# A state-space scan loop: weighing by pairs of states, a later sum, and a new order of PSUM places

## What was changed

C is loaded and weighed for two tiles at once (1152 columns). The 10 slots become 7 pairs, 14 slots; two pairs lie in XN, whose readers (the z matmuls) are waited for. The matmul that adds a tile to y comes six steps after its scan, one at each step, where it came three steps after, with some steps doing none or two. A user of a PSUM place is given the one that is expected to come free first; a spread whose place comes free late is put behind the addition. GpSimd prepares its input products 4 tiles ahead rather than 2, and the preparation of a later image is moved within the loop.

```diff
--- before.py
+++ after.py
@@ -127,7 +127,7 @@
         GZ = big(T2)
         DT = [big(L) for _ in range(3)]
         DDIAG = big(128)
-        CT = [big(L) for _ in range(10)]
+        CT = [big(2 * L) for _ in range(5)]
         BT = [big(L) for _ in range(3)]
         DECAY = [big(L) for _ in range(3)]
         DTX = [big(L) for _ in range(2)]
@@ -135,7 +135,7 @@
         STAGE = [big(L)[64:128, :] for _ in range(3)]
         XNR = BIG[:, pos[0]:pos[0] + N]
         TMP = [big(L) for _ in range(2)]
-        MORE = [big(L) for _ in range(2)]
+        MORE = big(2 * L)
 
         pos[0] = 0
         LG, PR, S1, S2, RST, CNT = (big(NT * EX) for _ in range(6))
@@ -146,7 +146,10 @@
 
         SQ = RING[:, 0:N]
 
-        SLOT = [RING[:, i * L:(i + 1) * L] for i in range(8)] + MORE
+        SLOT_PAIR = ([RING[:, 2 * i * L:2 * (i + 1) * L] for i in range(4)] + [MORE] +
+                     [XN[:, 2 * i * L:2 * (i + 1) * L] for i in range(2)])
+        PAIRS = len(SLOT_PAIR)
+        SLOT = [t[:, i * L:(i + 1) * L] for t in SLOT_PAIR for i in range(2)]
         SLOTS = len(SLOT)
 
         AEXP, ANEG = SM[:, 0:DS], SM[:, DS:2 * DS]
@@ -157,8 +160,8 @@
 
         Y_PAIR = 3
         POOL_U = (3, 7, 11, 15)
-        V_AFTER, BC_AFTER = 1, 9
-        AHEAD = 2
+        V_AFTER, BC_AFTER = 6, 10
+        AHEAD, POOL_AHEAD = 2, 4
         PREPARED = 2
 
         def par(name):
@@ -218,7 +221,7 @@
         high_set, rest_mm, middle_set, last_mm, low_set = (sem("high_set"), sem("rest_mm"), sem("middle_set"),
                                                            sem("last_mm"), sem("low_set"))
         rows_stored = [sem(f"rows_stored{i}") for i in range(3)]
-        c_loaded = [sem(f"c_loaded{i}") for i in range(10)]
+        c_loaded = [sem(f"c_loaded{i}") for i in range(5)]
         b_loaded = [sem(f"b_loaded{i}") for i in range(3)]
         sp_step, sp_set, dt_set, dtx_set = sem("sp_step"), sem("sp_set"), sem("dt_set"), sem("dtx_set")
         b_spread, decay_set, u_dve, u_pool, scanned = (sem("b_spread"), sem("decay_set"), sem("u_dve"), sem("u_pool"),
@@ -266,23 +269,40 @@
         DVE_TILES = [n for n in range(NTILES) if n % DS not in POOL_U]
         USERS = []
         for n in range(NTILES):
-            USERS.append(("tile", n))
             if n // DS + PREPARED < B and n % DS == V_AFTER:
                 USERS.append(("v", n // DS + PREPARED))
             if n // DS + PREPARED < B and n % DS == BC_AFTER:
                 USERS.append(("bc", n // DS + PREPARED))
+            USERS.append(("tile", n))
+
+        def released(user):
+
+            kind, i = user
+            if kind == "tile":
+                return i + 1
+            return (i - PREPARED) * DS + (V_AFTER - 0.7 if kind == "v" else BC_AFTER + 2.0)
+
+        HELD, PLACES, OWNER_AHEAD = [None] * 3, {}, {}
+        for user in USERS:
+            place = min(range(3), key=lambda p: -1 if HELD[p] is None else released(HELD[p]))
+            PLACES[user], OWNER_AHEAD[user] = place, HELD[place]
+            HELD[place] = user
 
         def place_of(user):
 
-            return USERS.index(user) % 3
+            return PLACES[user]
 
         def wait_place(engine, user):
 
-            k = USERS.index(user)
-            if k < 3:
+            if OWNER_AHEAD[user] is None:
                 return
-            kind, i = USERS[k - 3]
+            kind, i = OWNER_AHEAD[user]
             engine.wait_ge({"tile": scanned, "v": v_set, "bc": low_set}[kind], i + 1)
+
+        def late(n):
+
+            owner = OWNER_AHEAD["tile", n]
+            return owner is not None and released(owner) > n - 1.6
 
         def wait_slot(engine, n):
 
@@ -469,28 +489,35 @@
                 sp.wait_ge(staged, b + 1)
                 sp.dma_start(BCD[b].rearrange("w d s t -> (w d s) t"), STAGE[b % 3]).then_inc(rows_stored[b % 3], 16)
 
-            def spread_row(dst, b, w, s, loaded):
+            def spread_rows(dst, b, w, s, count, loaded):
 
                 for d in range(2):
-                    sp.dma_start(dst[d * DI:(d + 1) * DI, :],
-                                 BCD[b, w, d, s].unsqueeze(0).to_broadcast([DI, L])).then_inc(loaded, 16)
+                    rows = BCD[b, w, d, s:s + count].rearrange("s t -> (s t)")
+                    sp.dma_start(dst[d * DI:(d + 1) * DI, :], rows.unsqueeze(0).to_broadcast([DI, count * L])).then_inc(loaded, 16)
+
+            def load_b(n):
+                m = POOL_TILES.index(n)
+                if m >= 3:
+                    sp.wait_ge(u_pool, m - 2)
+                spread_rows(BT[m % 3], n // DS, 0, n % DS, 1, b_loaded[m % 3])
+
+            def load_c(k):
+                if k >= 5:
+                    sp.wait_ge(weighted, k - 4)
+                spread_rows(CT[k % 5], 2 * k // DS, 1, 2 * k % DS, 2, c_loaded[k % 5])
 
             for b in range(PREPARED):
                 store_rows(b)
-            for n in range(NTILES):
-                b, s = n // DS, n % DS
-                if s == 0:
-                    sp.wait_ge(rows_stored[b % 3], 16 * (b // 3 + 1))
-                if n >= 10:
-                    sp.wait_ge(weighted, n - 9)
-                spread_row(CT[n % 10], b, 1, s, c_loaded[n % 10])
-                if s in POOL_U:
-                    m = POOL_TILES.index(n)
-                    if m >= 3:
-                        sp.wait_ge(u_pool, m - 2)
-                    spread_row(BT[m % 3], b, 0, s, b_loaded[m % 3])
-                if s == DS - 1 and b + PREPARED < B:
-                    store_rows(b + PREPARED)
+            for n in range(-POOL_AHEAD, NTILES):
+                m = n + POOL_AHEAD
+                if m < NTILES and m % DS == 0:
+                    sp.wait_ge(rows_stored[m // DS % 3], 16 * (m // DS // 3 + 1))
+                if m in POOL_TILES:
+                    load_b(m)
+                if n >= 0 and n % 2 == 0:
+                    load_c(n // 2)
+                if n >= 0 and n % DS == DS - 1 and n // DS + PREPARED < B:
+                    store_rows(n // DS + PREPARED)
 
             out_v = out.rearrange("(g p i) c -> p g (i c)", g=GROUPS, p=TOK)
             yt_v = YT.rearrange("p (g r) -> p g r", g=GROUPS)
@@ -539,18 +566,19 @@
                 wait_slot(pool, n)
                 nc.gpsimd.tensor_tensor(SLOT[n % SLOTS], BT[m % 3], DTX[n // DS % 2], ALU.mult).then_inc(u_pool, 1)
 
-            def weigh(n):
-                pool.wait_ge(scanned, n + 1)
-                pool.wait_ge(c_loaded[n % 10], 32 * (n // 10 + 1))
-                slot = SLOT[n % SLOTS]
-                nc.gpsimd.tensor_tensor(slot, slot, CT[n % 10], ALU.mult).then_inc(weighted, 1)
+            def weigh(k):
+
+                pool.wait_ge(scanned, 2 * k + 2)
+                pool.wait_ge(c_loaded[k % 5], 32 * (k // 5 + 1))
+                slots = SLOT_PAIR[k % PAIRS]
+                nc.gpsimd.tensor_tensor(slots, slots, CT[k % 5], ALU.mult).then_inc(weighted, 1)
 
             step_sizes(0)
-            for n in range(-AHEAD, NTILES + 1):
-                if n >= 1:
-                    weigh(n - 1)
-                if n + AHEAD in POOL_TILES:
-                    inputs_on_pool(n + AHEAD)
+            for n in range(-POOL_AHEAD, NTILES + 1):
+                if n >= 2 and n % 2 == 0:
+                    weigh(n // 2 - 1)
+                if n + POOL_AHEAD in POOL_TILES:
+                    inputs_on_pool(n + POOL_AHEAD)
                 if n >= 0 and n % DS == 9 and n // DS + 1 < B:
                     step_sizes(n // DS + 1)
 
@@ -721,16 +749,16 @@
             for n in range(-AHEAD, NTILES):
                 m = n + AHEAD
                 b = m // DS + PREPARED
-                if b < B and m % DS == BC_AFTER + 2:
-                    middle(b, place_of(("bc", b)))
-                if m < NTILES:
-                    decay(m)
-                if b < B and m % DS == V_AFTER + 1:
+                if b < B and m % DS == V_AFTER:
                     step_inputs(b, place_of(("v", b)))
                 if b < B and m % DS == BC_AFTER + 1:
                     stage_rows(b, place_of(("bc", b)))
                 if b < B and m % DS == BC_AFTER + 2:
+                    middle(b, place_of(("bc", b)))
+                if b < B and m % DS == BC_AFTER + 3:
                     low(b, place_of(("bc", b)))
+                if m < NTILES:
+                    decay(m)
                 if m // DS + 1 < B and 4 <= m % DS < 8:
                     softplus(m // DS + 1, m % DS - 4)
 
@@ -940,14 +968,15 @@
                 dve.wait_ge(z_set, 2 * (b // GROUPS + 1))
                 nc.vector.tensor_tensor(img(GZ, b), img(GZ, b), pair(Y_PAIR), ALU.mult).then_inc(gated_y, 1)
 
-            LATE = [V_AFTER + 1, BC_AFTER + 1]
             for n in range(-AHEAD, NTILES):
+                if n == 10:
+                    dve.wait_ge(z_mm, 2 * J)
                 if n >= 0:
                     scan(n)
                 for m in (n + 1, n + 2):
-                    if m in DVE_TILES and m - (1 if m % DS in LATE else 2) == n:
```

(26 more changed lines are left out.)

## The computation

```python
def step(h, inp):
    dA_t, dBx_t, C_t = inp
    h = dA_t * h + dBx_t
    y = jnp.einsum('bds,bs->bd', h, C_t)
    return (h, y)
dt = jax.nn.softplus(dt @ dt_w.T + dt_b)
dA = jnp.exp(dt[..., None] * A)
dBx = dt[..., None] * Bm[:, :, None, :] * xc[..., None]
_, ys = lax.scan(step, h0, (dA, dBx, Cm))      # time first
y = (ys + xc * D) * jax.nn.silu(z)             # then y @ out_w.T
y_fwd + flip(mamba(flip(x)))                   # both directions
```

## Baseline

| What | us |
| --- | --- |
| Time, median of 3 (lowest, highest) | 906.16 (897.13, 906.7) |
| Profiled execution: time, span | 901.04, 899.3 |
| Busy in the span: TensorE, VectorE, GpSimd, ScalarE | 708.9, 721.3, 516.2, 369.3 |
| Gate operations (L941): first and last start | 345.9, 804.7 |
| 610 to 640 us of the span, busy: TensorE, VectorE, GpSimd, ScalarE | 24.09, 28.21, 29.28, 16.02 |
| 370 to 780 us: GpSimd's waits for scans (L546) | 7.3 + 1.6 + 1.4 |
| 370 to 780 us: VectorE's waits for the spread of B (L924) | 16.8 |

### One profiled run, no edit

One profiled execution on the slowest core, in us unless ns is written; L12 is line 12 of the kernel. 1 busy time (PEld: TensorE's weight loads), 2 busy tenths in 40 slices (PEclk: granted clock), 3 DMA queues, 4 the chain that ended last, 5 costly groups with the idle time before them and its releaser, 6 DMA issues. The chain is left out here.

```text
span 899.3 us, 19137 instructions
## 1 busy us (share of the span) xinstructions
PE 708.9 (79%) x7722; PEld 442.3 (49%) x7722; DVE 721.3 (80%) x938; ACT 369.3 (41%) x585; POOL 516.2 (57%) x407
## 2 busy tenths in 40 slices
PE   7987886699877387788878878887887787787696
PEld 3554553356554154544544544454454454446363
DVE  3998887763320489999999989999999999974998
ACT  2220002156536755545555555555455554321000
POOL 5000000000010489999999999999999999970043
PEclk9999998889989799999999999999999999998799
DMA  4000000000004256666666665666667666600001
GB/s 162 5 4 4 5 4 2 3 1 1 1 1 126 74 171 210 197 187 190 212 194 188 197 203 177 189 209 196 189 189 213 187 198 205 195 30 1 0 12 41
DMA packets 55866, 102.81 MB, mean 114 GB/s; under 512 B 11169, under 2 KB 13345, under 8 KB 55777
## 3 DMA queue, kind: packets, MB, share of 16 engines
q1 hardware_dynamic: 55552, 100.73, 36.6%
q0 software_dynamic: 224, 0.85, 0.2%
HBM read 98.00 MB, written 3.54 MB: 113 GB/s over the span
## 5 line engine op out<-in xcount | busy, mean ns | idle before, releaser
L546 POOL TENSOR_TENSOR ring<-ring,big 128x576 f32<-128x576 f32 x206 | 285.1, 1406 | 13.7 <-DVE ring L936 11.8
L184 PE MATMUL banks<-ring,main_params 128*128 128x288 f32 x824 | 244.2, 426 | 4.6 <-POOL ring L546 2.8
L936 DVE TENSOR_TENSOR_SCAN ring<-big,banks 128x576 f32<-128x576 f32 x154 | 202.6, 1340 | 2.3
L184 PEld LDWEIGHTS banks<-ring,main_params 128*128 128x128 f32 x824 | 146.4, 192 | 60.0 <-POOL ring L546 15.7
L924 DVE TENSOR_TENSOR banks<-banks,big 128x576 f32<-128x576 f32 x192 | 143.0, 745 | 24.0 <-PE banks L1218 21.4
L718 ACT ACTIVATE big<-big,small 128x576 f32<-128x576 f32 x192 | 142.2, 764 | 27.3 <-DVE ring L936 21.5
L523 POOL COPY big<-normed 128x288 f32<-128x288 f32 x8 | 3.0, 429 | 244.2 <-DVE normed L422 244.2
L1217 PE MATMUL banks<-big,selectors 96*128 96x512 bf16 x192 | 74.5, 390 | 80.0 <-DVE ring L936 37.4
L356 PE MATMUL banks<-big 32*32 32x288 f32 x3712 | 96.9, 429 | 21.3 <-issue 17.2
L790 DVE SCALAR_TENSOR_TENSOR big<-big 128x288 f32<-128x288 f32 x216 | 93.6, 512 | 0.0
L718 ACT ACTIVATE banks<-big,small 128x576 f32<-128x576 f32 x64 | 47.4, 741 | 108.2 <-DVE ring L936 86.9
(11 more groups left out here) (166 smaller groups left out, 962.5 us busy)
## 6 DMA issues: line engine op xcount, KB each, us to landing
big<-bc_rows SPq DMA_DIRECT2D x640, 144.0 KB, 3.2
bc_rows<-big SPq DMA_DIRECT2D x16, 144.0 KB, 2.4
residual<-x_in SPq DMA_DIRECT2D x2, 576.0 KB, 5.8
out<-big SPq DMA_DIRECT2D x2, 512.0 KB, 3.0
main_params<-main_in SPq DMA_DIRECT2D x1, 895.0 KB, 8.7
big<-front_in POOLq DMA_DIRECT2D x1, 574.5 KB, 5.7
experts<-experts_in SPq DMA_DIRECT2D x1, 512.0 KB, 9.0
row_selectors<-rows_in POOLq DMA_DIRECT2D x1, 256.0 KB, 5.9
```

The source lines that it names most:

```text
L184: last = nc.tensor.matmul(PS[rows, 2 * p + a, 0:HALF], lhsT, rhs[:, bass.ds(at + a * HALF, HALF)], start=start, stop=stop, skip_group_chec ...
L546: nc.gpsimd.tensor_tensor(slot, slot, CT[n % 10], ALU.mult).then_inc(weighted, 1)
L936: nc.vector.tensor_tensor_scan(slot, DECAY[m % 3], place, 0.0, ALU.mult, ALU.add).then_inc(scanned, 1)
```

## On the chip

The kernel now needs 3.3% less time.

The kernel after the change takes 872.05 us (median of 4, 870.64 to 873.59) against 906.43 us: the ratio is 0.9665, with a 95% interval of 0.9622 to 0.9709. The profiled execution took 870.64 us, with a span of 868.8 us, against 901.04 us and 899.3 us before. The loop holds all of that: from VectorE's first product in it (L952 now) to the last gate operation (L969 now) it is 772.71 - 304.52 = 468.2 us, where it was 804.71 - 305.05 = 499.7 us.

The account below looks back on a forecast made before the run. The prediction took GpSimd to set the scan loop's pace, at 30.9 us per image, with VectorE close behind. Its sum was 906 - 17 (pairs) - 6 (idle time) + 1 (tail) = 884 us, range 873 to 897.

Parts of the forecast that it names:

- The term for the pairs: Scan loop: GpSimd's 8 weighings of 1152 columns instead of 16 of 576 save 1.05 us per image, 17 us total.
- The term for the idle time: Scan loop: 14 slots and the later sum remove 0.4 of GpSimd's 0.8 us idle per image, 6 us in all.
- The condition that it named: Scan loop: 6 us idle gain only if new PSUM place order shortens spread waits; otherwise VectorE limits near 30 us.
- The strongest way to a slower time: Loop: in-order TensorE holds back the spread for a late pair; VectorE loses 16 x 1.8 us; 917 us, chance slower 0.07.
- The tail: After the last scan: the last pair takes 1.2 us more than a single weighing, counted as +1 us.

## Afterwards

### Why the prediction was right, and where its terms were off

The direction and the cause were right: 884 us was forecast in a range of 873 to 897, and 872.05 us was measured. The gain was under-forecast, 22 us against 34.

**Main cause.** The scan loop's pace was set by GpSimd, which did 22 operations of 1.37 us for each image, 30.1 us, and stood idle for the remaining 0.8 us of 30.9. The change cut the work to 28.95 us by weighing two tiles, 1152 columns, in one operation (a pair), and took the idle time away. The loop now takes 28.98 us per image, without a wait of GpSimd from 370 to 740 us. With the weighings made as single operations again, and all else of the change kept, the kernel took 888.65 us. So the pairs are worth 16.6 us on top of the rest, and the rest (the later sum, the slots, the order) 16 us without them, against a kernel before of 904.64 us in that comparison. The two do not simply add up: the pairs pay only where TensorE's additions come late enough, as shown below. VectorE is now as much a limit as GpSimd: its own pace is 28.94 us per image, with pairs and, until GpSimd holds it up, without them.

**The term for the pairs was right.** It was worked out from the slope between two other sizes of operation (456 ns for 128 columns, 731 ns for 256): 2644 ns for a pair, and 17 us in all. The pair takes 2632 ns and the next operation starts 2.595 us after it, where two single weighings take 2 x 1.365 = 2.73 us; the saving was 16.6 us. At 2.15 ns a column some 0.16 us of an operation are left that do not grow with its size, and a pair pays them once. The Trainium skill ("GPSIMD Engine Reference", section 3.1) has about 2.6 cycles per element for an operation with two inputs and a clock of 1.2 GHz, which would be 2.17 ns, an estimate. The trace agrees, with 2.15 ns. The Trainium skill lists in that section a dispatch cost for each instruction too, without a figure for GpSimd; here the part that does not grow is the 0.16 us.

**The term for the idle time was the one that was mis-sized.** The prediction gave the later sum and the extra slots half of GpSimd's idle time, 0.4 us per image or 6 us. All 0.8 us went: 0.8 x 16 = 13 us of the 16 us that the change without the pairs was worth are that idle time. The half that the prediction kept back rested on no row. Although a pair has to wait for its second scan, GpSimd shows no wait for a scan from 370 to 740 us in the kernel after; the margin is small, since around 552 us and again around 581 us the second scan ends only 0.3 us before its pair starts. With 13 us in place of 6 the sum would have come to 877 us. It subtracted from the median of 906 us terms that had been read in an execution of 901.04 us; taken from that execution they give 872 us. What the slower executions of the kernel before did in addition is not shown.

**The condition that it named was met, but not by the means that it named.** It made the gain in idle time hang on shorter waits of VectorE for the spread of B, and expected these from the new order of PSUM places. The waits did go, from 16.8 us between 370 and 740 us to none. But with the places handed out strictly in turn, and all else of the change kept, they are 2.2 us and the kernel took 872.67 us: picking the place that comes free first is worth nothing here. What the gain hangs on is the later sum. With the sum three tiles behind again, and pairs, 14 slots and new places kept, the waits are 12.8 us and the kernel took 902.45 us, the time of before (ratio 0.9985, 0.9959 to 1.0012). And with pairs put alone into the kernel before, they are 32.7 us, and it took 926.47 us, 22 us slower.

**The strongest way to a slower time was the real one, and the later sum is what closes it.** The prediction feared that TensorE, which works through its list in order, would hold back the spread of B while it waited for a late pair. In the kernel with pairs and the sum three behind, the trace shows exactly this: an addition waits 2.06 us for its pair, the spread behind it is late, VectorE stands 1.10 us, and GpSimd then 0.40 us for the next scan. With the sum six behind, TensorE has no wait for GpSimd from 370 to 740 us. The later sum alone, with single weighings and 10 slots, was worth 10 us (894.98 against 904.84 us), so the earlier sum costs something even without pairs, and more with them: 30 us (902.45 against 872.05 us). Six steps instead of three and an even list of additions instead of an uneven one came together each time; which of the two counts was not tried. The Trainium skill ("Perfetto Trace Analysis", section Optimizing Scalar/DVE Operations) says of ScalarE and VectorE that larger operations can help a saturated engine, and that breaking operations up may help where an engine that is not saturated makes others idle. On GpSimd, busy for 29.28 of 30 us in the kernel before, the runs show that being saturated is not enough: the larger operations alone made the kernel before slower (904.64 to 926.47 us), and with the sum six behind they made it faster (888.65 to 872.05 us).

**The slots or the early products also count.** With 10 slots and GpSimd's products two tiles ahead, all else kept, the kernel took 882.26 us, 10 us more than with 14 slots and four tiles. The trace shows a wait of VectorE of 0.5 us for such a product about once an image, and one of GpSimd as long for the scan of the same tile; whether the slots or the early products count stays open.

**The tail came out at its size, in part by luck.** The prediction gave the last pair 1.2 us more than a single weighing, behind the last scan. From the start of the last scan to the start of the last gate operation there were 804.71 - 799.53 = 5.18 us and are now 772.71 - 766.30 = 6.41 us: 1.2 us more. The trace has two more terms, of about 1 us each, that cancel: GpSimd starts the last pair 0.2 us after the end of the last scan, where it came to the last single weighing 1.1 us after it, and TensorE then has two tiles to add, where it had one.

What stays open: the kernel before also had one wait of VectorE of about 1.25 us an image, for a spread whose place ScalarE was still reading. The later sum alone leaves it (15.0 us in 370 us), and the full change has it not, even with places in turn (2.2 us). So something else in the rest of the change ended it, such as the moved preparation, the late spread put behind the addition, or the extra slots; none of these was tried alone.

### What to carry to other kernels

Where an engine that is saturated works on small pieces, joining two of them saves the fixed part of one; but whoever consumes the result in an in-order list has to move back too, or its wait blocks what stands behind it in that list. Here three steps were too few for pairs and six were enough; nothing between was tried. Read the gain as two terms, the work taken away and the idle time of the engine that sets the pace, and ask of each consumer how many steps behind it stands. A term for idle time can be all of it where the change ends the waits that caused it. And ask what the next engine's own pace is: here VectorE's, 28.94 us per image, lies so close to GpSimd's 28.95 us that less work for GpSimd alone would gain next to nothing, an estimate from these two figures.

### What the runs showed that was not expected

TensorE's granted clock falls once, for some microseconds, in the loop of both profiled executions, before and after. The engines that set the pace lost time with it in one and none in the other. In the kernel before, stretches of 4 us (busy TensorE, weight load, VectorE, ScalarE, GpSimd, then the granted clock):

```profile
528.00:532.00 4.00, 2.09 (x11) 1.05 (x9) 4.00 (x5) 3.40 (x6) 4.00 (x4) 1.00 0.77 239
532.00:536.00 4.00, 3.76 (x10) 2.76 (x11) 4.00 (x5) 2.51 (x4) 3.29 (x3) 0.65 0.65 210
536.00:540.00 4.00, 4.00 (x18) 2.79 (x17) 2.24 (x3) 0.95 (x2) 3.04 (x3) 0.92 0.56 187
```

And in the kernel after:

```profile
445.00:449.00 4.00, 2.16 (x10) 1.12 (x9) 4.00 (x5) 2.40 (x4) 4.00 (x3) 0.97 0.87 211
449.00:453.00 4.00, 4.00 (x13) 2.52 (x12) 4.00 (x5) 0.96 (x2) 4.00 (x3) 0.60 0.91 214
453.00:457.00 4.00, 3.74 (x18) 2.32 (x16) 4.00 (x5) 2.87 (x5) 4.00 (x2) 1.00 0.89 237
```

Before, the clock averaged 0.65 from 532 to 536 us, a mix of its two levels, 2.4 GHz (1.00) and 1.2 GHz, after a stretch in which TensorE had been busy for 2.09 of 4 us; in the next stretch VectorE was busy for only 2.24 of 4 us, and GpSimd for about 3. The wait of 1.76 us that the prediction quoted as the longest lies in this stretch, whereas the usual wait for the spread was 1.25 us. The two images around it took 31.22 and 32.55 us from gate to gate instead of 30.87, 2 us more in all. After, a fall to 0.60, behind 2.16 busy of 4 us, leaves VectorE and GpSimd at 4.00 of 4 us. What sets off a fall is not shown: in the kernel before, TensorE was busy for only 1.84 of 4 us from 436 to 440 us, and the clock stayed at 1.00.

That the fall costs nothing after fits a sum that stands six tiles behind and gives TensorE time to catch up. A fall late in the loop of two more runs points the same way: in the kernel before with the later sum alone (first row) GpSimd works on, and in the kernel after with the sum three behind (second row) it stands for about 1 us.

```profile
768.00:772.00 4.00, 3.51 (x10) 2.46 (x11) 4.00 (x5) 1.63 (x3) 4.00 (x4) 0.64 0.65 213
```

```profile
748.00:752.00 4.00, 4.00 (x10) 2.91 (x11) 4.00 (x4) 2.69 (x4) 2.94 (x2) 0.59 0.86 223
```

The second of these has another fall, from 764 to 768 us, in which GpSimd was busy throughout and VectorE for 2.62 of 4 us. So few falls do not prove it.
